# Exponentials and a counting row in a PSUM bank, and pair sums two at a time, in a graph layer's edge loop

## The diff under test

The exponentials are written twice: first into a new PSUM bank `p_w`, which DVE's message multiplication reads, then (behind the wait for the sum of two steps before) into the message tile, for the sums of weights. The counting row of the selection lies in the same bank, copied there once, as float32 in place of bfloat16. DVE now waits itself for the sum of two steps before, ahead of the message; PE waits for the second copy. The new bank comes from the query scratch, which goes from three banks to two. The pair sums of a piece, four in one step so far, are done two and two in two steps; the other query pieces move to other steps, and the addition to the residual moves from the first steps of the next group to the last of its own.

```diff
-SCR = 3
+SCR = 2
 FR = 8
-PIECES = ("T0 T1 P000 P001 P002 P003 G0 P010 P011 P012 P013 G1 N0 P020 P021 P022 P023 N1 P030 P031 P032 P033 S0 P100 P101 P102 P103 "
+PIECES = ("T0 T1 P000 P001 P002 P003 G0 P010 P011 P012 P013 G1 P020 P021 P022 P023 N0 P030 P031 P032 P033 N1 S0 P100 P101 P102 P103 "
           "P110 P111 P112 P113 P120 P121 P122 P123 P130 P131 P132 P133 S1 O0 O1").split()
+PAIR_STEPS = (((2, 3), (5, 6), (8, 9), (11, 12)), ((15, 16), (17, 18), (19, 20), (21, 22)))
+WEIGH_STEPS = ((4, 7, 10, 13), (17, 19, 21, 23))
...
+            p_w = ps("p_w", [P, 512], c)
...
                 def body(s, k, n, last):
                     j = k % R
+                    act.wait_ge(logit_ready, s + 1)
+                    act.activation(p_w[:, 0:TC * H].rearrange("p (u h) -> p u h", u=TC), lg[j % 2][:], ACT.Exp).then_inc(weight_ready, 1)
                     wait(act, msg_summed, s - 1)
-                    act.wait_ge(logit_ready, s + 1)
-                    act.activation(msg[j % 2][:, :, D:ROW], lg[j % 2][:], ACT.Exp).then_inc(weight_ready, 1)
+                    act.activation(msg[j % 2][:, :, D:ROW], lg[j % 2][:], ACT.Exp).then_inc(denom_ready, 1)
...
-                    dve.tensor_tensor(sel[j][:], iota_bf[:].unsqueeze(1).broadcast_to([P, TC, P]),
+                    dve.tensor_tensor(sel[j][:], p_w[:, P:2 * P].unsqueeze(1).broadcast_to([P, TC, P]),
                                       d.unsqueeze(2).broadcast_to([P, TC, P]), ALU.is_equal).then_inc(sel_ready, 1)
...
-                def query(k, n, last):
-                    if last is not None and (k == 0 or k == 1 and last < GROUPS_Q - 1):
-                        add_mix(last, k)
+                def query(k, n):
                     if n is None:
                         return
-                    if k in (4, 6):
-                        times_gram(n, (4, 6).index(k))
-                    elif k in (8, 11):
-                        invert_norm(n, (8, 11).index(k))
-                    elif k in (17, 28):
-                        scale_y(n, (17, 28).index(k))
+                    if k in (5, 8):
+                        times_gram(n, (5, 8).index(k))
+                    elif k in (11, 14):
+                        invert_norm(n, (11, 14).index(k))
+                    elif k in (16, 25):
+                        scale_y(n, (16, 25).index(k))
+                    elif k == 28 or k == 29 and n < GROUPS_Q - 1:
+                        add_mix(n, k - 28)
...
                     dve.wait_ge(weight_ready, s + 1)
+                    wait(dve, msg_summed, s - 1)
                     m4 = msg[j % 2][:, :, 0:D].rearrange("p u (h e) -> p u h e", h=H)
-                    dve.tensor_tensor(m4, g3[:, :, 0:D].rearrange("p u (h e) -> p u h e", h=H), msg[j % 2][:, :, D:ROW].unsqueeze(3).broadcast_to([P, TC, H, C]), ALU.mult).then_inc(msg_ready, 1)
-
+                    dve.tensor_tensor(m4, g3[:, :, 0:D].rearrange("p u (h e) -> p u h e", h=H), p_w[:, 0:TC * H].rearrange("p (u h) -> p u h", u=TC).unsqueeze(3).broadcast_to([P, TC, H, C]), ALU.mult).then_inc(msg_ready, 1)
+
+                dve.tensor_copy(p_w[:, P:2 * P], iota_bf[:])
...
                     pe.wait_ge(msg_ready, s + 1)
+                    pe.wait_ge(denom_ready, s + 1)
                     pe.wait_ge(sel_ready, s + 1)
...
-                def sum_pairs(n, g, m):
+                def sum_pairs(n, g, m, half):
                     pe.wait_ge(act_freed, act_count(n, f"T{g}"))
-                    for h in range(HALF):
+                    for h in range(2 * half, 2 * half + 2):
...
-                    pairs = {2: (0, 0), 4: (0, 1), 9: (0, 2), 11: (0, 3), 15: (1, 0), 17: (1, 1), 21: (1, 2), 22: (1, 3)}
-                    sums = {6: (0, 0), 8: (0, 1), 12: (0, 2), 14: (0, 3), 18: (1, 0), 20: (1, 1), 24: (1, 2), 26: (1, 3)}
...
+                    for g in range(2):
+                        for m in range(FCH):
+                            if k == WEIGH_STEPS[g][m]:
+                                weigh(n, g, m)
+                            if k in PAIR_STEPS[g][m]:
+                                sum_pairs(n, g, m, PAIR_STEPS[g][m].index(k))
+                    if k in (4, 7):
+                        gram(n, (4, 7).index(k))
+                    elif k in (10, 13):
+                        norm(n, (10, 13).index(k))
+                    elif k in (14, 23):
+                        sum_far(n, (14, 23).index(k))
+                    elif k in (15, 24):
+                        weigh_rest(n, (15, 24).index(k))
+                    elif k in (26, 27):
+                        project(n, k - 26)
```

More of the change, by code:

```diff
@@ L861, in gps_layer @@
             weight_ready = sem("weight_ready", c)
+            denom_ready = sem("denom_ready", c)
             msg_ready = sem("msg_ready", c)
@@ L1000, in square @@
                     act.activation(feat[slot(name)][:], bank(name)[:], ACT.Square).then_inc(act_freed, 1)
-                def square_pairs(n, g, m):
-                    for h in range(HALF):
-                        square(n, f"P{g}{m}{h}")
                 def query(n, k):
@@ L1010, in query @@
                             load(n + 1)
[L1011 to L1018, removed]
+                    elif k in (10, 13):
+                        take_norm(n, (10, 13).index(k))
+                    elif k in (14, 23):
+                        square(n, f"S{(14, 23).index(k)}")
+                    for g in range(2):
+                        for m in range(FCH):
+                            if k in PAIR_STEPS[g][m]:
+                                for h in range(2):
+                                    square(n, f"P{g}{m}{2 * PAIR_STEPS[g][m].index(k) + h}")
                 def body(s, k, n, last):
                     j = k % R
+                    act.wait_ge(logit_ready, s + 1)
+                    act.activation(p_w[:, 0:TC * H].rearrange("p (u h) -> p u h", u=TC), lg[j % 2][:], ACT.Exp).then_inc(weight_ready, 1)
                     wait(act, msg_summed, s - 1)
-                    act.wait_ge(logit_ready, s + 1)
-                    act.activation(msg[j % 2][:, :, D:ROW], lg[j % 2][:], ACT.Exp).then_inc(weight_ready, 1)
+                    act.activation(msg[j % 2][:, :, D:ROW], lg[j % 2][:], ACT.Exp).then_inc(denom_ready, 1)
                     select_turned(s + 3, (k + 3) // R % 2, (j + 3) % R)
@@ L1112, in body @@
                         accumulate(s - 2, j - 2, b)
-                    query(k, n, last)
+                    query(k, n)
                     dve.wait_ge(weight_ready, s + 1)
+                    wait(dve, msg_summed, s - 1)
                     m4 = msg[j % 2][:, :, 0:D].rearrange("p u (h e) -> p u h e", h=H)
-                    dve.tensor_tensor(m4, g3[:, :, 0:D].rearrange("p u (h e) -> p u h e", h=H), msg[j % 2][:, :, D:ROW].unsqueeze(3).broadcast_to([P, TC, H, C]), ALU.mult).then_inc(msg_ready, 1)
+                    dve.tensor_tensor(m4, g3[:, :, 0:D].rearrange("p u (h e) -> p u h e", h=H), p_w[:, 0:TC * H].rearrange("p (u h) -> p u h", u=TC).unsqueeze(3).broadcast_to([P, TC, H, C]), ALU.mult).then_inc(msg_ready, 1)
+                dve.tensor_copy(p_w[:, P:2 * P], iota_bf[:])
+                dve.drain()
                 select(0, 0)
```

## The program it belongs to

```python
e = a_src[src] + a_dst[dst]
e = jax.nn.leaky_relu(e, NEG_SLOPE)
...
ex = jnp.exp(e - m[dst])
denom = jax.ops.segment_sum(ex, dst, num_segments=N)
alpha = ex / (denom[dst] + EPS)
msg = xw[src] * alpha[:, :, None]
out = jax.ops.segment_sum(msg, dst, num_segments=N)
...
y = A * jnp.einsum('bhni,bhnj,bhije->bhne', qn, qn, kv_mod) + scale ** 2 * Bc * jnp.einsum('bhnd,bhde->bhne', qn, kv) + scale ** 4 * Cc * vsum
```

## Where the time went without the edit

| | before |
|---|---|
| median of 3 runs | 4142.17 us (4132.48 to 4146.18) |
| profiled execution | 4139.75 us, span 4138.0 us |
| PE busy | 2783.8 us (67%) |
| DVE busy | 2389.9 us (58%) |
| ACT busy | 1241.9 us (30%) |
| POOL busy | 2179.0 us (53%) |
| mean granted clock of PE, 0 to 4138 us | 0.804 |

### Its profile

How to read it: one execution, slowest core, us unless ns; L and a number is a source line. 1 busy time by engine, 2 the same in 40 slices (tenths; PEclk the granted TensorE clock), 3 DMA queues, 4 the chain that set the end, 5 groups by cost and what they waited for, 6 DMA issues and landing times. The chain is left out here.

```text
span 4138.0 us, 52008 instructions
## 1 busy us (share of the span) xinstructions
PE 2783.8 (67%) x12153; PEld 1786.8 (43%) x12153; DVE 2389.9 (58%) x5282; ACT 1241.9 (30%) x2631; POOL 2179.0 (53%) x2128
## 2 busy tenths in 40 slices
PE   5888847676666666766667675677775341999960
PEld 2444424444343443434334343344433241888850
DVE  7999955556555555565555565555655672322238
ACT  2333333333333333333333333333332110122210
POOL 2777755555555565655556566555656555222210
PEclk9999977877777787777777787777777755999985
DMA  4111133333333333333333333333333213777753
GB/s 126 32 30 30 32 91 100 112 99 104 103 95 103 107 103 102 103 108 96 102 89 111 97 104 109 95 110 100 110 94 110 70 54 113 240 233 233 233 175 128
DMA packets 305258, 453.64 MB, mean 110 GB/s; under 512 B 117079, under 2 KB 206148, under 8 KB 305017
## 3 DMA queue, kind: packets, MB, share of 16 engines
q0 software_dynamic: 87024, 243.45, 20.9%
q1 hardware_dynamic: 187469, 135.23, 11.2%
q10 hardware_dynamic: 30540, 72.47, 4.9%
HBM read 395.75 MB, written 56.83 MB: 109 GB/s over the span
## 5 line engine op out<-in xcount | busy, mean ns | idle before, releaser
L930 POOL DMA_INDIRECT rows_g<-node_rows,idx x1568 | 1571.1, 1002 | 1152.9 <-DVE msg L1116 680.7
L1145 PE MATMUL p_m<-msg,sel 128*128 128x264 f32 x3520 | 1141.7, 479 | 378.8 <-issue 284.4
L1145 PEld LDWEIGHTS p_m<-msg,sel 128*128 128x128 f32 x3520 | 783.5, 234 | 548.0 <-issue 399.9
L1116 DVE TENSOR_TENSOR msg<-rows_g,msg 128x1024 f32<-128x1024 f32 x440 | 536.6, 1220 | 248.9 <-ACT msg L1024 177.2
L1162 PE MATMUL p_scr<-q_t,sel_sum 32*128 32x512 f32 x832 | 338.5, 783 | 357.0 <-ACT qfeat L1000 221.3
L1024 ACT ACTIVATE msg<-lg 128x32 f32<-128x32 f32 x440 | 100.0, 227 | 1085.8 <-DVE lg L1110 546.2
L1056 DVE TENSOR_TENSOR acc<-acc,p_m 128x264 f32 x440 | 188.9, 429 | 371.6 <-remote 335.3
L1000 ACT ACTIVATE qfeat<-p_scr 128x512 f32<-128x512 f32 x442 | 243.1, 595 | 490.5 <-remote 335.5
L987 ACT ACTIVATE sel_t<-apart,ones 128x512 bf16<-128x512 bf16 x443 | 319.8, 722 | 31.2 <-issue 1.0
L1047 DVE TENSOR_TENSOR sel<-iota_bf,dst_t 128x512 f32<-128x512 bf16 x441 | 304.6, 691 | 39.2 <-issue 21.2
L1725 POOL DMA_INDIRECT moe<-ysb,token x128 | 123.8, 967 | 377.9 <-DVE ysb L1713 356.4
(11 more groups left out here) (310 smaller groups left out, 3208.5 us busy)
## 6 DMA issues: line engine op xcount, KB each, us to landing
dst_all<-dst_bc ACTq DMA_DIRECT2D x112, 512.0 KB
wa<-in_L_ffn_w_dram SPq DMA_DIRECT2D x64, 512.0 KB
wb<-in_L_ffn_w_dram SPq DMA_DIRECT2D x64, 512.0 KB
rows_g<-node_rows,idx POOLq DMA_INDIRECT x1568
xs<-slot_x SPq DMA_DIRECT2D x64, 258.0 KB, 3.9
ya<-moe SPq DMA_DIRECT2D x48, 256.0 KB, 2.9
bb<-in_L_ffn_b_dram SPq DMA_DIRECT2D x64, 128.0 KB
qs<-qn_dram ACTq DMA_DIRECT2D x14, 512.0 KB
```

Source lines behind the costliest of these rows:

```text
L930: pool.indirect_dma_start(rows_g[:, j, u, :], None, node_rows, bass.IndirectOffsetOnAxis(ap=idx[q][:, j, u:u + 1], axis=0)).then_inc(gathe ...
L1116: dve.tensor_tensor(m4, g3[:, :, 0:D].rearrange("p u (h e) -> p u h e", h=H), msg[j % 2][:, :, D:ROW].unsqueeze(3).broadcast_to([P, TC, H, ...
L1145: mm = pe.matmul(p_m[j % 2][:, 0:ROW], sel[j][:, u, :], msg[j % 2][:, u, :], start=(u == 0), stop=(u == TC - 1))
```

## Expected

The prediction took the edge loop's quiet step to be set by DVE and its short trip to ACT, with pair steps adding waits. Sum: 4142 - 100 + 30, about 4070 us, range 3965 to 4160.

## Timing with the edit

Run time went up by 1.4%.

The changed kernel took 4186.64 us (median of 10 runs, 4170.91 to 4197.57) against 4134.20 us for the kernel before (10 runs, 4105.01 to 4146.18): a ratio of 1.0136, with a 95% interval of 1.0109 to 1.0162. It is slower by about 52 us. Ratios here leave out single runs that fell into a slower state of the chip, which the medians keep: two of ten with the operands back in SBUF, one of ten with two waits added.

The account below looks back on a forecast made before the run.

Parts of the forecast that it names:

- the operand in PSUM at nothing: Edge loop: DVE's own work hardly shorter; GpSimd's 1002 ns gathers perhaps freed, but GpSimd mostly waits for DVE; no gain counted.
- minus 100 us from the pair steps: Edge loop: two pair sums per step with two banks fit inside the quiet step, so PE need not wait; minus 100 us.
- Plus 30 us for the second exponential and the waits: Each edge step: 227 ns more on ACT, mostly in slack, and about four more instructions and waits; 30 us given back.
- The standstills stay: Edge loop: DVE's "remote" waits, 103.4 us in 800 us, the largest loss, remain; several engines stand still together.
- the rival named with it: Edge loop: code arrives late, added instructions lengthen the waits by a fifth, nothing gained; 4210 us; chance of slower 0.17.

Follow-up runs that it names:

- query half alone: Kernel before with only two scratch banks, pair sums by two and the new steps; one exponential, operands in SBUF, no added waits: 4124.73 us, 0.9989.

## Afterwards

### Why the prediction was wrong

The prediction was 4070 us, faster; the change made the kernel slower, 4134.20 to 4186.64 us.

**The main cause: DVE's operands in PSUM.** The changed kernel with the exponentials and the counting row back in SBUF, and everything else of the change kept, took 1.0021 of the kernel before (0.9982 to 1.0061), against 1.0136 (1.0109 to 1.0162) for the change. The place of the operands is worth 1.0136 - 1.0021 = 1.15 of the 1.36%, about 48 us; by the intervals it could be some 30 to 65 us. With the operands in PSUM DVE's own operations are no longer than before (a message takes 1215 ns, 1224 with them in SBUF). What is longer is its standstills, the waits for nothing that the profile names (in one execution of each kernel, from the first message to the last): at the new steps 835 and 846 us in the loop in two kernels with the operands in PSUM, 738 and 747 in two with them in SBUF.

**The step that failed: the operand in PSUM at nothing.** The forecast saw that it might free GpSimd's gathers, and held that "little of that reaches the end", because GpSimd mostly waits for DVE (for its messages it waited 680.7 us of a loop of 2713, a quarter). The gathers did get shorter (1002 to 948 ns), and the time went the other way, by the 48 us. In the kernel before, a gather that starts inside a DVE message with two operands in SBUF is often held up. The timeline of the kernel before, a message and the gathers around it:

```profile
1472.59 0.95 POOL L930 DMA_INDIRECT rows_g<-node_rows,idx  x1 [0.30 <-issue]
...
1473.34 1.23 DVE L1116 TENSOR_TENSOR msg<-rows_g,msg 128x1024 f32<-128x1024 f32 x1 [0.78 <-issue]
...
1473.85 1.54 POOL L930 DMA_INDIRECT rows_g<-node_rows,idx  x1 [0.30 <-issue]
```

The gather that starts inside the message takes 1.54 us in place of 0.95. Of the 295 gathers that started inside a message, 176 took over 1.1 us; in the changed kernel none of 265 did. The Trainium skill, in "SBUF — State Buffer", section "SBUF: two separate sides", has a rule for this: DVE and GpSimd share one pair of ports as an exclusive lock, and a DVE operation with two SBUF inputs takes it against a GpSimd operation that reads SBUF. Whether a gather is such an operation the page does not say; the traces fit it: with one input in PSUM, gathers of over 1.1 us went from 189 to 11 of 1568. Seen by itself that is a gain, and it was one where GpSimd set the loop: with a drain added ahead of each chunk, the changed kernel was 180 us faster than the kernel before with the same drain, and its gathers took 189 us less.

Here GpSimd does not set the loop. It waited 680.7 us for messages before, and 782.1 us after. The further an unbroken series of gathers has run, the slower DVE goes through its steps. Worked out from the traces (a series is gathers less than 1 us apart; us of series time per message started in it):

| since the start of the series, us | before | after | change, operands in SBUF |
|---|---|---|---|
| 0 to 4 | 4.5 | 4.4 | 4.3 |
| 4 to 8 | 5.1 | 5.5 | 5.1 |
| 8 to 12 | 7.9 | 12.6 | 9.1 |
| 12 to 16 | 8.6 | 87 (3 messages in 262 us) | 11.7 |
| over 16 | 27 (13 in 355 us) | none in 88 us | 13 (27 in 350 us) |

After 12 us of gathers the changed kernel all but stands still until the slots are full; the kernel before gets on until about 16 us and slows down then. This table shows that the two go together, not which causes which, since a series also ends because DVE stands still and frees no slot: when GpSimd may run only two chunks ahead, the same count gives 17 us per message from 4 to 8 us and 4.8 from 8 to 12.

That unbroken series are needed for the standstills was shown by adding a drain to GpSimd ahead of each chunk, which ends every series after four gathers: DVE's standstills fell from 835 to 45 us in the changed kernel and from 870 to 43 in the kernel before, and no assertion, an instruction of DVE's list, took over 35 ns, where 26 and 11 of 877 had taken over 600. Both kernels became slower even so, since the drain itself made GpSimd the limit. That GpSimd's run-ahead matters with the operand in PSUM was shown by letting it run two chunks ahead in place of four: the ratio went from 1.0136 to 1.0048 (1.0019 to 1.0076). It was far less than the 3 to 10% that I expected of it. How the operand's place lengthens the standstills was not settled, by gathers that come closer together or by another way: the attempts to slow the gathers alone either bound the whole loop (7.5 us a chunk) or did not slow them (1.25 us apart as ever).

**The step "minus 100 us from the pair steps" was wrong as well, and in us it was the larger miss.** The query half alone, with two banks and pair sums by two, took 0.9989 of the kernel before (0.9953 to 1.0024): about 5 us in place of 100. The forecast scaled DVE's 56.8 us of waits for exponentials in 800 us to 185 us in the loop and took just over half of it for time that pair steps had cost. These waits did not fall: over the whole run they were 177.2 us before, 202.7 with the query half alone and 184.8 in the change. With the query half alone DVE's standstills did fall, from 870 to 738 us, but its waits for named engines and transfers grew from 226 to 342. In the change PE's wait for free banks did fall from 71.0 to 27.8 us in those 800 us, but PE got a new one, 58.0 us for squares to weigh. And 1218 of the loop's 2713 us lay before in steps of over 8 us, of which spreading the pair sums left nearly all (1175 us with the query half alone).

**"Plus 30 us for the second exponential and the waits" was about right.** The change with operands in SBUF against the query half alone is 1.0021 against 0.9989, 0.3% or some 13 us, with overlapping intervals. Taken one after the other, the steps, the added instructions and the operands' place are thus worth -5, +13 and +48 us; the forecast had -100, +30 and nothing. It counted about four more instructions and waits a step; the trace has 985 records more, 2.2 a step.

**"The standstills stay" did not hold, and the rival named with it had the right place and a reason that the runs speak against.** The query half shortened the standstills (870 to 738 us) and the operands in PSUM lengthened them again (747 to 835). The row that the forecast went by, DVE's unexplained waits ahead of its accumulation, showed only 103.4 and 117.0 us in the 800 us. The rival, at 4210 us, said that code arrives late and added instructions lengthen the standstills. It came nearer to the measured time than the forecast, but two waits a step, some 880 instructions, added to the kernel before left it at 0.9962 (0.9924 to 1.0000), and taking two waits a step out of the change left it at 1.0107 (1.0043 to 1.0171). With the drain on GpSimd the same lists ran without standstills. And the traces record the transfers of code: in 47 of the 103 steps of over 8 us before, and in 46 of 106 after, none was under way. The Trainium skill, in "Runtime: NRT & Kernel Launch", section "Instruction fetch mechanics", holds the fetching of code in a long list to be mostly hidden; these runs and traces give no sign against that.

### What to carry to other kernels

Before an operand is moved to free another engine, ask whether that engine sets the loop: the whole change was worth 180 us where GpSimd's gathers were the limit, and the operands' new place cost 48 us where they were not. A wait that a view names (PE for squares) is worth only what the steps that hold it add to the time, so sort the steps by length first: here 103 of 440 steps held 45% of the loop, and the wait that was taken away was not what made them long. One row of unexplained waits can grow while their sum falls, so add them up over the loop, and against a kernel that differs in one thing. When a change has two halves, put one half back by itself; putting the operands back told more here than all readings of the trace.

### What the runs showed of the hardware that I had not expected

From 3226 to 3239 us of the changed kernel, in a step that took 14.05 us where a quiet one takes 3.68, DVE's list goes on at one instruction in about 0.70 us, be it a register load, an operation or an assertion. The view of one line of the changed kernel (L1097, the register load ahead of the selection: operation, count, shortest/median/longest ns), first from 3205 to 3226 us, ahead of that stretch:

```profile
L1097 DVEq TENSOR_LOAD <-tables x5: 298/300/312, 3207.1 to 3222.1; - x5
L1097 DVEq FUSED_REGOPS  x5: 190/190/190, 3207.5 to 3222.4; - x5
L1097 DVEq SEQ_ASSERT  x5: 23/23/23, 3207.7 to 3222.6; - x5
```

and then inside it, from 3226 to 3239 us:

```profile
L1097 DVEq TENSOR_LOAD <-tables x1: 702/702/702, 3229.5 to 3229.5; - x1
L1097 DVEq FUSED_REGOPS  x1: 17/17/17, 3230.9 to 3230.9; - x1
L1097 DVEq SEQ_ASSERT  x1: 691/691/691, 3231.6 to 3231.6; - x1
```

An assertion of 23 ns takes 691 ns, and the register operations, 17 ns long, start 0.7 us ahead of the assertion. Such assertions stand almost only late in an unbroken series of gathers (34 of 37 at least 10 us into one), and there is none where a drain ends every series after four. What other engines wait for comes late too. In the changed kernel's timeline the sums of two steps end at 1253.64 and 1257.66, by ends that the profile models, and the accumulation that DVE makes of the first starts 9.3 us after it, when GpSimd's series has ended (1262.02). Whether the sum or its signal was late the rows do not tell.

```profile
1251.61 2.03 PE L1151 MATMUL p_m<-msg,sel 128*128 128x264 f32 x8
...
1255.63 2.03 PE L1151 MATMUL p_m<-msg,sel 128*128 128x264 f32 x8
...
1261.07 0.95 POOL L934 DMA_INDIRECT rows_g<-node_rows,idx  x1 [0.30 <-issue]
...
1262.94 0.43 DVE L1058 TENSOR_TENSOR acc<-acc,p_m 128x264 f32 x1 [6.64 <-remote]
```

GpSimd's own gathers keep their 1.25 us all the while. By what way a long series holds the other engines was not found.

On GpSimd, one-column fills of 0.11 us fit into the 0.30 us between two gathers, one or two of them, without moving the next gather; a drain after four gathers held the next chunk back by about 2.5 us (3.73 us from one gather's start to the next, in place of 1.25).
